# Graph-attention layer on one core: the last supports made among the first row's scores, the second row's first masks among the first row's probabilities

**Trace summary.** One profiled execution on the slowest core, in us unless ns is written; L12 is line 12 of the kernel. 1 busy time (PEld: TensorE's weight loads), 2 busy tenths in 40 slices (PEclk: granted clock), 3 DMA queues, 4 the chain that ended last, 5 costly groups with the idle time before them and its releaser, 6 DMA issues.

```text
span 1870.7 us, 23669 instructions
## 1 busy us (share of the span) xinstructions
PE 1817.0 (97%) x8710; PEld 867.2 (46%) x8710; DVE 980.3 (52%) x2067; ACT 657.8 (35%) x1062; POOL 67.8 (4%) x80
## 2 busy tenths in 40 slices
PE   6999969999999999999999999999999999999999
PEld 3444434444444444444444444444444444444444
DVE  7765445565656556676677887767761311200000
ACT  3332444444444444544454554544530000000000
POOL 0000000000000000000000000000000000000000
PEclk9999989999999999999999999999999999999999
DMA  5101266666677777888889999999989966744400
GB/s 184 47 28 50 85 156 163 163 172 172 180 182 187 177 200 180 186 204 207 219 200 231 234 228 256 252 243 251 264 181 238 266 188 182 196 113 110 109 17 22
DMA packets 531893, 323.81 MB, mean 173 GB/s; under 512 B 411216, under 2 KB 468560, under 8 KB 521552
## 3 DMA queue, kind: packets, MB, share of 16 engines
q1 hardware_dynamic: 531792, 322.51, 67.4%
HBM read 142.08 MB, written 79.69 MB: 119 GB/s over the span
## 4 chain that ended last, share of the span: by engine, by line
PE 80%; DVE 6%; DMA 6%; ACT 4%; issue 3%; SPq 1%; POOL 0%; DVEq 0%; ACTq 0%; POOLq 0%
PE banks L1018 28%; PE banks L1096 24%; PE banks L1138 24%; PE banks L1024 4%; DMA arena<-shared 2%; ACT probs L569 2%; DMA adj_scratch<-shared 2%; DMA x_sb<-in_x 1%; DVE shared L695 1%; DVE probs L838 1%; ACT shared L599 1%; DVE probs L846 1%; SPq L374 1%; ACT shared L563 1%; DVE shared L820 1%
## 5 line engine op out<-in xcount | busy, mean ns | idle before, releaser
L1096 PE MATMUL banks<-s_hi,arena 128*128 128x512 f16 x2048 | 629.9, 380 | 0.0
L1096 PE MATMUL banks<-s_lo,arena 128*128 128x512 f16 x1024 | 388.9, 380 | 0.0
L1096 PEld LDWEIGHTS banks<-s_hi,arena 128*128 128x128 f16 x2048 | 200.7, 98 | 233.0 <-issue 1.6
L599 ACT ACTIVATE shared<-probs 128x512 f16<-128x512 f32 x237 | 147.4, 626 | 255.3 <-DMA arena<-shared 230.4
L695 DVE SCALAR_TENSOR_TENSOR shared<-probs,shared 128x512 f16<-128x512 f32 x237 | 164.1, 695 | 124.1 <-ACT shared L599 124.1
L1018 PE MATMUL banks<-gT_hi 128*128 128x512 f16 x576 | 219.3, 381 | 1.4 <-DVE s_lo L695 1.4
L1018 PE MATMUL banks<-gT_lo,gT_hi 128*128 128x512 f16 x576 | 219.3, 381 | 0.0
L1018 PE MATMUL banks<-gT_hi,gT_lo 128*128 128x512 f16 x576 | 219.1, 380 | 0.0
L985 DVE TENSOR_TENSOR s_lo<-s_lo,probs 128x512 f32<-128x512 f32 x32 | 22.1, 692 | 367.6 <-ACT s_lo L664 367.6
L838 DVE CUSTOM_DVE_ANT_0 probs<-banks,shared 128x512 f32<-128x512 f32 x144 | 98.8, 691 | 204.1 <-PE banks L1018 202.3
L1138 PE MATMUL banks<-gT_hi,arena 128*128 128x512 f16 x512 | 194.0, 379 | 0.0
(11 more groups left out here) (89 smaller groups left out, 1648.1 us busy)
## 6 DMA issues: line engine op xcount, KB each, us to landing
arena<-in_adj SPq DMA_DIRECT2D x64, 1024.0 KB, 6.2
adj_scratch<-shared SPq DMA_DIRECT2D x128, 256.0 KB, 5.6
scores_scratch<-scoresT_sb SPq DMA_DIRECT2D x112, 256.0 KB, 2.3
probs<-scores_scratch SPq DMA_DIRECT2D x112, 256.0 KB, 3.6
s_lo<-in_adj SPq DMA_DIRECT2D x16, 1024.0 KB, 5.7
arena<-in_x SPq DMA_DIRECT2D x8, 1024.0 KB, 5.4
x_sb<-in_x SPq DMA_DIRECT2D x32, 256.0 KB, 3.9
x_scratch<-x_sb SPq DMA_DIRECT2D x32, 256.0 KB, 5.7
```

What stands on the lines that cost most here:

```text
L599: nc.scalar.activation(stage[slot][:, 0], probs[:, c * CW:(c + 1) * CW], ACT.Copy, scale=P_SCALE).then_inc(pT_hi_made, 1)
L1096: last = nc.tensor.matmul(att_ps[i % 2], pT[:, c, h, b, :], s[:, j, :], start=(j == 0 and m == 0), stop=(j == TILES - 1 and m == 2))
```

**Timings so far.**

| what | value |
| --- | --- |
| profiled execution, device time | 1872.58 us |
| its span | 1870.7 us |
| TensorE (PE) busy | 1817.0 us, 97% |
| VectorE (DVE) busy | 980.3 us, 52% |
| ScalarE (ACT) busy | 657.8 us, 35% |
| PE busy in 220 to 230, 230 to 240, 240 to 250, 250 to 260 us | 8.44, 7.48, 0.00, 6.16 us |
| granted clock in the same four stretches | 1.00, 1.00, 0.62, 0.53 |
| DMA share in the same four stretches | 0.28, 0.56, 0.88, 0.89 |

**Computes.**

```python
h = relu(layernorm(x))
node_att = softmax(h @ node_w, axis=0)
g = h @ edge_w                              # kernel: gT_hi, gT_lo
e = where(adj > 0, g @ g.T, -9e15)          # scores, masks
support = h @ weight                        # kernel: s_hi, s_lo
x = x + (adj * node_att * softmax(e, axis=1)) @ support + bias
h1 = relu(layernorm(x))
out = x + relu((adj @ h1) @ weight1)
```

**Change tried.** The supports of the last group (tiles 28 to 31) are no longer made in `project` but after chunks 1, 3, 5 and 7 of row 0's scores, on all three engines; the weight and a third hidden-state buffer move to the arena for that, and the last group's logits are taken earlier. Row 1's first four masks, the copies of its raw chunks 1 to 3, two of its moved scores with their stores, and two casts of its adjacency are put between row 0's probability pieces.

```diff
@@ buffers
-        w_hl = shared[:, 4096:8192].rearrange("p (h k n) -> p h k n", h=2, k=KD)
+        w_hl = arena[:, 4].bitcast(f16).rearrange("p (h k n) -> p h k n", h=2, k=KD)
+        hT = [a.rearrange("p (h k n) -> p h k n", h=2, k=KD)
+              for a in (probs[:, 0:2048].bitcast(f16), probs[:, 2048:4096].bitcast(f16), arena[:, 3].bitcast(f16))]
-        hg = arena[:, 2:4].rearrange("p a n -> p (a n)").bitcast(f32).rearrange("p (s t d) -> p s t d", s=2, t=GT)
+        hg = [arena[:, a].bitcast(f32).rearrange("p (t d) -> p t d", t=GT) for a in (3, 2)]
@@ SyncE
             def transpose_probs(i, c):
                 n = i * CHUNKS + c
                 sp.wait_ge(pT_lo_made, n + 1)
+                if n == 0:
+                    sp.wait_ge(s_done, TILES)
...
-                for c in range(i // SUPER + 1, CHUNKS):
+                for c in range(i // SUPER + 1 if i != 1 else 3, CHUNKS):
                     store_scoresT(i, c)
                 for c in range(CHUNKS):
                     transpose_probs(i, c)
+                    if i == 0 and c in (4, 5):
+                        store_scoresT(1, c - 3)
@@ ScalarE
+            def s_hi_of(j, t):
+                act.wait_ge(s_done, j + 1)
+                nc.scalar.activation(s_hi[:, bass.ds(j, 1)].rearrange("p o d -> p (o d)"), s_ps[t % 2],
+                                     ACT.Copy, scale=S_SCALE / (H_SCALE * W_SCALE)).then_inc(s_hi_made, 1)
...
-            project(GROUPS - 1, 1, False)
+            project(GROUPS - 3, 0)
+            project(GROUPS - 2, 2)
+            project(GROUPS - 1, None, supports=False)
...
-                for c in range(R + 1, CHUNKS):
+                for c in range(R + 1 if i != 1 else BPC, CHUNKS):
                     raw_of(i, c)
                     if c > R + 1:
                         copy_scoresT(i, c - 1)
+                    if i == 0 and c % 2:
+                        s_hi_of((GROUPS - 1) * GT + c // 2, c // 2)
...
                 exp_part(i, 2)
+                if i == 0:
+                    cast_adj(1, 0)
                 p_hi_of(i, 0)
                 exp_part(i, 3)
+                if i == 0:
+                    cast_adj(1, 1)
                 p_hi_of(i, 1)
                 if i >= 3:
                     y_hi_of(i - 3)
-                if i + 1 < TILES:
+                if 0 < i < TILES - 1:
                     cast_adj(i + 1, 0)
                 p_hi_of(i, 2)
+                if i == 0:
+                    raw_of(1, 1)
                 p_hi_of(i, 3)
-                if i + 1 < TILES:
+                if i == 0:
+                    raw_of(1, 2)
+                    copy_scoresT(1, 1)
+                if 0 < i < TILES - 1:
                     cast_adj(i + 1, 1)
                 p_hi_of(i, 4)
+                if i == 0:
+                    raw_of(1, 3)
+                    copy_scoresT(1, 2)
...
-            act.wait_ge(s_done, TILES)
             for i in range(TILES):
                 step(i)
@@ VectorE
-                for c in range(min(R, MASKED_EARLY), CHUNKS):
+                for c in range(min(R, MASKED_EARLY) if i != 1 else BPC, CHUNKS):
                     if c in (4, 6):
                         make_penalty(i, c // 2)
                     mask_scores(i, c)
+                    if i == 0 and c % 2:
+                        s_lo_of((GROUPS - 1) * GT + c // 2, c // 2)
...
-                        if c in (3, 4):
+                        if i and c in (3, 4):
                             make_penalty(i + 1, c - 3)
...
                     p_lo_of(i, c)
+                    if i == 0 and c < BPC:
+                        if c % 2 == 0:
+                            make_penalty(1, c // 2)
+                        dve.wait_ge(pT_lo_made, c + 1)
+                        mask_scores(1, c)
@@ TensorE
+            def support(j, slot, t):
+                wait_from(pe, s_lo_made, j - 1)
+                rows = slice(t * P, (t + 1) * P)
+                product(s_ps[t % 2], lambda a, k: hT[slot][:, a, k, rows], lambda b, k: w_hl[:, b, k, :], s_done)
...
-            project(GROUPS - 1, 1, False)
+            project(GROUPS - 3, 1, 0)
+            project(GROUPS - 2, 0, 1)
+            project(GROUPS - 1, 2, None, supports=False)
...
                 if c == 0:
                     wait_from(pe, x1_made, i - 1)
+                    if i == 0:
+                        pe.wait_ge(s_lo_made, TILES)
...
                 for c in range(R, CHUNKS):
+                    if i == 0 and c == CHUNKS - 1:
+                        pe.wait_ge(g_lo_made, GROUPS * KD)
                     make_scores(i, c)
                     if c > R + 1:
                         transpose_scores(i, c - 1)
+                    if i == 0 and c % 2:
+                        support((GROUPS - 1) * GT + c // 2, 2, c // 2)
...
-            pe.wait_ge(s_lo_made, TILES)
+            pe.wait_ge(g_lo_made, (GROUPS - 1) * KD + 2)
             for i in range(TILES):
                 step(i)
```

More of the change, by code:

```diff
@@ L206, in build_program @@
             "p (c h b n) -> p c h b n", c=CHUNKS, h=2, b=BPC)
-        hT = probs[:, :].bitcast(f16).rearrange("p (s h k n) -> p s h k n", s=2, h=2, k=KD)
+        w_hl = arena[:, 4].bitcast(f16).rearrange("p (h k n) -> p h k n", h=2, k=KD)
+        hT = [a.rearrange("p (h k n) -> p h k n", h=2, k=KD)
+              for a in (probs[:, 0:2048].bitcast(f16), probs[:, 2048:4096].bitcast(f16), arena[:, 3].bitcast(f16))]
         xg = arena[:, 0:2].rearrange("p a n -> p (a n)").bitcast(f32).rearrange("p (s t d) -> p s t d", s=2, t=GT)
-        hg = arena[:, 2:4].rearrange("p a n -> p (a n)").bitcast(f32).rearrange("p (s t d) -> p s t d", s=2, t=GT)
+        hg = [arena[:, a].bitcast(f32).rearrange("p (t d) -> p t d", t=GT) for a in (3, 2)]
         stage_edge = s_lo[:, 24:32, :].rearrange("p a b -> p (a b)").bitcast(f32)
@@ L527, in hT_hi, with project @@
                 act.wait_ge(hT_done, g * KD + k + 1)
+                if slot == 2 and k == 0:
+                    act.wait_ge(logits_made, (GROUPS - 1) * GT)
                 wait_from(act, s_done, (g - 1) * GT)
-                nc.scalar.activation(hT[:, slot, 0, k], hT_ps[k % 2], ACT.Relu).then_inc(hT_hi_made, 1)
-            def project(g, slot, ahead):
+                nc.scalar.activation(hT[slot][:, 0, k], hT_ps[k % 2], ACT.Relu).then_inc(hT_hi_made, 1)
+            def s_hi_of(j, t):
+                act.wait_ge(s_done, j + 1)
+                nc.scalar.activation(s_hi[:, bass.ds(j, 1)].rearrange("p o d -> p (o d)"), s_ps[t % 2],
+                                     ACT.Copy, scale=S_SCALE / (H_SCALE * W_SCALE)).then_inc(s_hi_made, 1)
+            def project(g, ahead, supports=True):
                 first = isinstance(g, int) and g == 0
                 for m in range(KD):
-                    if ahead and not first:
-                        hT_hi(g + 1, m, 1 - slot)
+                    if ahead is not None and not first:
+                        hT_hi(g + 1, m, ahead)
                     act.wait_ge(g_done, g * KD + m + 1)
@@ L538, in project @@
                                          scale=G_SCALE / (H_SCALE * W_SCALE)).then_inc(g_hi_made, 1)
-                for t in range(GT):
+                for t in range(GT if supports else 0):
                     if first:
                         hT_hi(1, t, 1)
-                    act.wait_ge(s_done, g * GT + t + 1)
-                    nc.scalar.activation(s_hi[:, bass.ds(g * GT + t, 1)].rearrange("p o d -> p (o d)"), s_ps[t % 2],
-                                         ACT.Copy, scale=S_SCALE / (H_SCALE * W_SCALE)).then_inc(s_hi_made, 1)
+                    s_hi_of(g * GT + t, t)
             for k in range(KD):
@@ L548, in _ @@
             hi_of_weight(w_hl[:, 0].rearrange("p k n -> p (k n)"), stage_w, weight_in)
-            project(0, 0, True)
+            project(0, 1)
             hi_of_weight(w1_hl[:, 0].rearrange("p k n -> p (k n)"), stage_w1, w1_in)
-            with act.Fori(0, (GROUPS - 2) // 2) as s:
-                project(s * 2 + 1, 1, True)
-                project(s * 2 + 2, 0, True)
-            project(GROUPS - 1, 1, False)
+            with act.Fori(0, (GROUPS - 4) // 2) as s:
+                project(s * 2 + 1, 0)
+                project(s * 2 + 2, 1)
+            project(GROUPS - 3, 0)
+            project(GROUPS - 2, 2)
+            project(GROUPS - 1, None, supports=False)
             def cast_adj(i, q):
@@ L729, in normalise @@
                 for t in range(GT):
-                    nc.vector.tensor_scalar(hg[:, slot, t], xg[:, slot, t], moments[:, t, 0:1], rstd[:, t:t + 1],
+                    nc.vector.tensor_scalar(hg[slot][:, t], xg[:, slot, t], moments[:, t, 0:1], rstd[:, t:t + 1],
                                             ALU.subtract, ALU.mult).then_inc(h_made, 1)
@@ L735, in add_logits @@
                 wait_from(dve, logits_made, g * GT + t)
-                nc.vector.scalar_tensor_tensor(out=node_products, in0=hg[:, slot, t], scalar=0.0, in1=node_w_sb[:, :],
```

(57 more changed lines are left out.)

**Estimate beforehand.** The prediction took TensorE's idling behind a chain of other engines, paced by two staging slots, as the limit where the change acts; 1.4 + 9.1 + 1.2 - 1.5, about 10 us less, gave 1857.5 us, range 1851 to 1864.

**Effect.** The edit hardly moved the run time (-0.48%).

The kernel with the change took 1861.43 us, the median of five runs (1859.01 to 1863.24); the kernel before, run beside it, 1869.01 us. The ratio is 0.9952, with a 95% interval from 0.9934 to 0.9970: about 9.0 us less (0.0048 x 1869.01), between 5.6 and 12.3. Run once more beside the kernel before it gave 0.9948, from 0.9935 to 0.9962. The span of the profiled execution is 1858.7 us. The forecast was 1857.5 us in a range from 1851 to 1864.

What follows compares the result with a forecast made beforehand.

Steps and rivals of the forecast that it cites:

- Three chunks of five: Before the first row's products: second-row score chunks 3, 4 and 5 with transposes move into TensorE's standstill, about 9.1 us gained.
- The staging of the first row's probabilities: First row's probability pieces: two casts ahead and more transfers beside the transposes make the last piece 1 to 2 us later.
- The strongest rival: Inserted masks, copies and stores delay the staging chain by much more than the work moved; about 1874 us, slower 0.04.
- The 1.4 us wait for the last support: TensorE's wait for the last support: moving the supports removes no matmul but fills this wait, 1.4 us gained.
- Half of a slow restart: TensorE's first chunk after the standstill, 4.89 us instead of 2.59: up to 2.3 us to gain, 1.2 us counted.
- The gain was to be kept: After 272 us: TensorE is almost always busy there, so the whole gain of about 10 us should last.

**Why the prediction was right.**

**The main cause.** The kernel got about 9 us faster because TensorE does three of the second row's eight score chunks, with their transposes, inside a standstill in which it did nothing before. From the restart to the first row's products it needed 18.55 us before (253.84 to 272.39) and 9.05 us after (254.92 to 263.97). Of these 9.5 us three chunks and their transposes, at 3.03 us each, are 9.1. The restart is 1.08 us later, so the products begin 8.42 us earlier, and the measured 9.0 us (5.6 to 12.3) agree with that. With the masks, copies and stores moved alone the kernel took 0.9951 of the time before (0.9937 to 0.9966), with the supports moved alone 0.9987 (0.9975 to 0.9998).

**Point by point.**

- Three chunks of five, at 3.03 us each, were to leave the path, 9.1 us in all. That is what happened: two chunks instead of five stand between the restart and the products. Which three was read from TensorE's own order: each chunk is followed by the transpose of the chunk before, so the fifth chunk's copy, made behind the last probability piece, holds what follows.
- The staging of the first row's probabilities was to slip by 1 to 2 us, 1.5 in the sum. With the masks, copies and stores moved alone the last piece came 1.43 us later and TensorE restarted 1.97 us later; in the change, where the earlier supports win part of it back, it was 0.54 and 1.08 us. The half of this 1.08 us that arises behind the last piece was not in the sum: there VectorE first prepares the mask of the fifth chunk (0.42 us), and TensorE waits for ScalarE's copy of a moved score besides. The strongest rival, that the added work in the queues delays this chain by much more, did not happen: ScalarE does it while it would wait for a staging slot, and its longest such wait was still 3.53 us, after 4.48 before.
- The 1.4 us wait for the last support was to be a gain of its own. The wait is gone, and with the supports alone the first piece came 1.33 us and the restart 1.35 us earlier. On top of the masks it was worth less: TensorE restarted 0.89 us earlier than with the masks alone. In the time the supports' part on top of the masks can't be told from zero (0.9952 with them, 0.9951 without).
- Half of a slow restart, 1.2 us, was to be won back. This term was too large: the first chunk still ran mostly at half clock, 4.50 us against 4.89 before, and the gain is 0.4 us. TensorE stands for 7.4 us there, and the granted clock from 250 to 260 us is 0.51, near the 1.2 GHz level of the two. Even the 0.4 us are not shown to come from the change: this chunk took 4.20 us in a second profile of it, 3.64 us with the masks alone, and 3.71 us with the supports alone, though the wait ahead of it was longer there than before. With the wait filled by 32 useless matmuls that chunk ran at full clock, yet the products began only 0.42 us earlier, since a store that held a slot of the moved scores landed just behind. So even a fast restart would not have paid the term.
- From these pieces the products come 9.1 + 0.9 + 0.4 - 2.0 = 8.4 us earlier; the sum had 9.1 + 1.4 + 1.2 - 1.5 = 10.2. The mechanism was right, its largest term exact, and the three small ones were each 0.5 to 0.8 us too favourable.
- The gain was to be kept behind the stretch. It was: from the start of the first row's products to the end the kernel took 1598.3 us before and 1594.7 us after (1597.0 in a second profile), and TensorE's waits behind 275 us, taken by what ended them and without those that add up to under 1 us, came to 12.9 us before and 10.1 us after.

The Trainium skill, "TensorE: Matmul & The Clock Gate", section "HAM oscillation — how this bites in real kernels", says that waits for transfers between short stretches of work let TensorE's clock fall again, so that the work after each begins slow. The trace agrees, though TensorE waits for a copy of ScalarE here: after 7.4 us of waiting the transpose took 1.09 us and the chunk behind it 4.50, with the wait filled 0.63 and 2.59.

**Why more of the same did not help at first.** With masks of two more chunks moved the time stayed at 0.9952 of before: TensorE then stood for 5.36 us until a store of the second row's moved scores, issued behind all of the first row's transfers, landed and freed a slot. With this store and the next one issued earlier as well, and the last transpose one product chunk later, the products began at 257.67 us and the ratio was 0.9926 (0.9913 to 0.9940); with 14 useless matmuls in each of TensorE's two waits besides, 0.9917 (0.9903 to 0.9930), against 0.9948 (0.9935 to 0.9962) for the change on the same chip.

**What stays open.** Single executions of one kernel differ by several us for reasons outside this stretch: one profile with the products at 260.04 us had a span of 1865.9 us, another with 259.86 us one of 1855.6. What differs in the rest of the run was not looked into, so gains under some 2 us are read here from the traces alone.

**What to carry to other kernels.**

A standstill between two stages is filled by moving the consumer's first work into the producer's waits, but only as far as the in-order engine's own sequence reaches: follow that sequence to the first item whose input is still made behind the stretch. Then look for the next limit before moving more, in the in-order transfer queue too: a store that frees a slot can be issued far behind the moment its data are ready. Count a faster clock at a restart only where a trace shows it for that wait: here TensorE restarted slow after 7.4 us, but also after 3.07 us.

**What the runs showed of the hardware.**

Two profiles of kernels that wait alike can differ in TensorE's clock. In nine profiles, of the change and of variants of it, TensorE had the same wait of 3.63 us (3.64 in one) after row 1's third score chunk. In four of them (one of the change among them) the fourth chunk behind it, chunk 3 counted from 0, ran at the full granted clock, 2.59 us; in five the clock fell, at once or some matmuls into the chunk, which took 4.28 to 4.83 us. Two profiles of the change itself show both: its second one has the lower clock, and chunk 3 took 4.28 us (238.05 to 242.33):

```profile
230.00:240.00 10.00, 6.37 (x30) 2.82 (x28) 7.34 (x17) 7.35 (x12) 0.00 (x0) 0.94 0.44 95
240.00:250.00 10.00, 8.54 (x39) 4.03 (x37) 6.38 (x12) 4.82 (x8) 0.00 (x0) 0.89 0.98 236
```

It cost nothing there, because the next wait took it up (6.4 us against 7.4), and the products began at 263.71 us. The length of the wait alone does not decide: after shorter waits of 3.07 and 3.18 us, in two kernels in which masks of two more chunks were moved and two transposes put behind products, the clock had fallen in both profiles (transpose 1.09 us). After waits of 2.31 and 2.32 us it was full in all three profiles that have one (transpose 0.63 us). What does decide was not tried.

The transposing transfers were not of one length: on the chain of the kernel with the supports alone, three of them took 3.04, 5.74 and 3.05 us:

```profile
234.39 3.04 DMA arena<-shared
...
238.90 5.74 DMA arena<-shared
...
246.10 3.05 DMA arena<-shared
```

The long one runs just after SyncE has issued a load of 1 MB of adjacency (237.79 us), and the DMA share while it lasts is 1.02; in the two short ones it is 0.48 and 0.66. The Trainium skill, "DMA: Bandwidth & Descriptors", section "Issuing engines are not separate DMA queues", says that all transfers run on the same 16 engines and interleave, whoever issues them. The trace agrees as far as the sharing goes, since the same transfer is slower beside others; all of these are issued by SyncE, and no run took the load away.
